# Epsilon as a third triple of the variance aggregation, and four matmuls on zeros at other tiles

**Trace summary.** The page is one execution under the profiler, slowest core; times in us unless marked ns, Lnnn a source line. Parts: engine busy times, 40 slices in busy tenths (PEclk is TensorE's granted clock), DMA queues, the critical chain, the costliest instruction groups (busy, mean ns, idle before and its releaser), DMA issues.

```text
span 98.6 us, 2428 instructions; the slowest of 8 cores (97.4 to 98.6 us)
## 1 busy us (share of the span) xinstructions
PE 91.4 (93%) x807; PEld 60.8 (62%) x807; DVE 69.0 (70%) x215; ACT 52.7 (53%) x124; POOL 45.0 (46%) x106
## 2 busy tenths in 40 slices
PE   4899899999999999999999799999999999999940
PEld 1332445476768245435345258788789999999940
DVE  3878789988739749989422234994547799886861
ACT  3147663583548727968979487137866800413200
POOL 6505991013897719998897700440242002233240
PEclk9999999999999579999999999999999999999997
DMA  0452765043000000000120000000000000000001
GB/s 0 153 137 82 123 90 75 9 121 125 5 0 8 0 2 4 7 2 0 51 38 0 0 0 0 7 0 0 0 0 0 10 0 0 0 0 7 27 27 53
DMA packets 2787, 2.86 MB, mean 29 GB/s; under 512 B 856, under 2 KB 2232, under 8 KB 2776
## 3 DMA queue, kind: packets, MB, share of 16 engines
q1 hardware_dynamic: 2344, 2.06, 9.1%
q0 software_dynamic: 288, 0.40, 2.0%
q10 hardware_dynamic: 144, 0.26, 0.7%
HBM read 1.64 MB, written 0.26 MB: 19 GB/s over the span
## 4 chain that ended last, share of the span: by engine, by line
PE 63%; POOL 18%; DVE 6%; issue 5%; DMA 3%; ACT 2%; POOLq 1%
POOL scales L470 7%; PE bank_s L1196 5%; POOL probs L487 5%; PE bank_s L1157 4%; POOL nrm L459 3%; PE bank_ctx L1022 3%; PE bank_misc L900 3%; DMA w<-w_in 3%; PE bank_s L822 3%; PE bank_s L1206 3%; PE bank_s L958 2%; PE bank_misc L1196 2%; PE bank_s L1113 2%; PE bank_misc L1142 2%; PE bank_s L1096 2%
## 5 line engine op out<-in xcount | busy, mean ns | idle before, releaser
L577 ACT ACTIVATE probs<-bank_s 128x512 f32<-128x512 f32 x40 | 21.7, 597 | 6.7 <-PE bank_s L1000 3.1
L496 POOL TENSOR_TENSOR rstd<-var_eps,minus_half 128x1 f32<-128x1 f32 x16 | 8.8, 551 | 31.0 <-DVE var_eps L755 30.8
L690 DVE TENSOR_REDUCE row_max<-bank_s 128x4 f32<-128x512 f32 x16 | 10.6, 686 | 2.4 <-PE bank_s L980 2.4
L1022 PE MATMUL bank_ctx<-probs,v_aug 128*9 128x512 f32 (+3 forms) x128 | 11.9, 462 | 0.0
L688 DVE TENSOR_REDUCE row_max<-bank_s 128x1 f32<-128x512 f32 x16 | 10.3, 683 | 1.3 <-PE bank_s L980 1.3
L758 DVE TENSOR_SCALAR xn<-bank_s,mv,rstd 128x128 f32<-128x128 f32 x16 | 6.5, 407 | 2.3 <-POOL rstd L496 2.2
L979 PE MATMUL bank_s<-causal_x,ident_x 64*128 64x256 bf16 (+1 forms) x40 | 8.0, 260 | 0.0
L487 POOL TENSOR_SCALAR_AFFINE_SELECT probs<-probs 128x512 f32<-128x512 f32 x12 | 7.5, 632 | 1.0 <-ACT probs L577 1.0
L470 POOL TENSOR_SCALAR scales<-scales,eps_scaled,nrm 3x1 f32<-3x1 f32 x20 | 6.7, 334 | 1.6
L749 DVE BATCH_NORM_STATS2 stats<-bank_s 128x6 f32<-128x128 f32 x16 | 4.7, 296 | 3.5 <-PE bank_s L1106 2.9
L608 ACT ACTIVATE hid<-bank_s,b 128x128 f32<-128x128 f32 x16 | 4.5, 376 | 4.8 <-PE bank_s L1157 4.8
(11 more groups left out here) (211 smaller groups left out, 231.7 us busy)
## 6 DMA issues: line engine op xcount, KB each, us to landing
wi<-wi_in SPq DMA_DIRECT2D x1, 576.0 KB, 5.4
wabc<-wabc_in SPq DMA_DIRECT2D x1, 384.0 KB, 3.3
qk<-parts SPq DMA_DIRECT2D x6, 64.0 KB
qk<-parts POOLq DMA_DIRECT2D x6, 64.0 KB, 4.2
xT<-xT_in ACTq DMA_DIRECT2D x1, 256.0 KB, 3.6
out<-xn SPq DMA_DIRECT2D x4, 64.0 KB, 1.5
qk<-max_rows SPq DMA_DIRECT2D x12, 2.0 KB
w<-w_in SPq DMA_DIRECT2D x1, 80.0 KB, 3.1
```

What stands on the lines that cost most here:

```text
L496: nc.gpsimd.tensor_tensor(rstd[:, stage, i:i + 1], var_eps[:, stage, i:i + 1], minus_half[:, :], ALU.pow)._wait_ge(s_eps[stage], i + 1).th ...
L577: nc.scalar.activation(prob_tile(n, kind, pp, u), bank_s2[:, k % 3, :], ACT.Exp, scale=SCALE)._wait_ge(s_s2, k + 1).then_inc(s_exp, 1)
L690: best = v.tensor_reduce(row_max[:, n, 0:THIRDS + 1, pp, u], scores.rearrange("p (t c) -> p t c", c=P), AX_X, ALU.max)
L1022: last = mm(bank_ctx[32 * h:32 * h + HD + 1, j * P:SEQ], v_aug[:, j, HPQ * n + h, :], prob_block(n, j, h), start=(j == 0), stop=(j == KEY_ ...
```

**Old kernel.**

| | before |
|---|---|
| time, median of three runs | 100.14 us |
| the profiled execution: its time | 100.14 us |
| its span on the slowest core (core 4) | 98.6 us |
| busy in that span: TensorE, VectorE, ScalarE, GpSimd | 91.4, 69.0, 52.7, 45.0 us |
| cores 0, 1, 6: span, mean granted clock | 97.8, 97.4, 97.5 us, all 1.000 |
| cores 2, 3, 5: span, mean granted clock | 98.3, 97.9, 98.1 us; 0.979, 0.979, 0.980 |
| cores 4, 7: span, mean granted clock | 98.6, 98.4 us; 0.976, 0.976 |
| TensorE busy, core 4, 66 to 94.3 us | 28.3 of 28.3 us |

**Reference program.**

```python
def _layernorm(x, axis=-1, eps=1e-05):
    m = jnp.mean(x, axis=axis, keepdims=True)
    v = jnp.var(x, axis=axis, keepdims=True)
    return (x - m) / jnp.sqrt(v + eps)
...
x = _layernorm(x + _L0_attn_ref(x, ...))   # causal attention, 16 heads of 8, low-rank keys and values
x = _layernorm(x + _L0_ffn_ref(x, ...))    # low-rank MLP with gelu
x = _layernorm(x + _L1_attn_ref(x, ...))   # linear recurrence; its matrices divided by a norm from 10 power steps
x = _layernorm(x + _L1_ffn_ref(x, ...))    # gated MLP with silu, int weights
```

**Patch.** The statistics of a block get a third triple beside the two that `bn_stats` writes: count 0, mean 0 and 128 times epsilon as its sum of squares, set once by two memsets on VectorE at the start. The aggregation reads all three, so its variance has epsilon in it; the 16 additions, their tile and their semaphores are gone, and `root` reads the variance directly. The four matmuls on zeros stand ahead of `s1` tiles 12, 15, 18 and 21, where they stood ahead of 12, 14, 16 and 18.

```diff
-WARM_TILES = (12, 14, 16, 18)
+WARM_TILES = (12, 15, 18, 21)
...
-        stats = sb("stats", [P, 4, BLK, 6])
+        stats = sb("stats", [P, 4, BLK, 9])
...
-                nc.gpsimd.tensor_tensor(rstd[:, stage, i:i + 1], var_eps[:, stage, i:i + 1], minus_half[:, :],
-                                        ALU.pow)._wait_ge(s_eps[stage], i + 1).then_inc(s_root[stage], 1)
+                nc.gpsimd.tensor_tensor(rstd[:, stage, i:i + 1], mv[:, stage, i, 1:2], minus_half[:, :],
+                                        ALU.pow)._wait_ge(s_aggr[stage], i + 1).then_inc(s_root[stage], 1)
...
             v.memset(us[:, :, 0:1], 1.0 / P ** 0.5).then_inc(s_vset, 1)
+            v.memset(stats[:, :, :, 6:8], 0.0).then_inc(s_vset, 1)
+            v.memset(stats[:, :, :, 8:9], P * EPS_LN).then_inc(s_vset, 1)
             v.memset(max_wide[:, :, :, :].rearrange("p q i c -> p (q i c)").bitcast(F32), 0.0).then_inc(s_vset, 1)
...
-                v.bn_stats(stats[:, stage, i, :], BRANCH[stage][i][:, 0:P])._wait_ge(s_y[stage], i + 1).then_inc(s_stats[stage], 1)
+                v.bn_stats(stats[:, stage, i, 0:6], BRANCH[stage][i][:, 0:P])._wait_ge(s_y[stage], i + 1).then_inc(s_stats[stage], 1)
...
+                if (stage, i) == (0, 0):
+                    dve.wait_ge(s_vset, 5)
                 v.bn_aggr(mv[:, stage, i, :], stats[:, stage, i, :])._wait_ge(s_stats[stage], i + 1).then_inc(s_aggr[stage], 1)
-
-            def eps(stage, i):
-                v.tensor_scalar(var_eps[:, stage, i:i + 1], mv[:, stage, i, 1:2], EPS_LN, None, ALU.add)._wait_ge(s_aggr[stage], i + 1).then_inc(s_eps[stage], 1)
...
```

More of the change, by code:

```diff
@@ L208, in build_program @@
         x_b = sb("x_b", [P, BLK, P])
-        stats = sb("stats", [P, 4, BLK, 6])
+        stats = sb("stats", [P, 4, BLK, 9])
         mv = sb("mv", [P, 4, BLK, 2])
-        var_eps = sb("var_eps", [P, 4, BLK])
         rstd = sb("rstd", [P, 4, BLK])
@@ L291, in build_program @@
         s_aggr = [sem(f"norm_{k}_moments_ready") for k in range(4)]
-        s_eps = [sem(f"norm_{k}_variances_ready") for k in range(4)]
         s_root = [sem(f"norm_{k}_inverse_deviations_ready") for k in range(4)]
@@ L792, in _ @@
             last_ctx_recip(1); last_ctx_norm(1); copy_power(1); moments(0, 0); moments(0, 1); aggr(0, 0); aggr(0, 1)
-            eps(0, 0); eps(0, 1); copy_power(2); moments(0, 2); norm(0, 0); moments(0, 3); norm(0, 1); copy_t(0, 0)
-            aggr(0, 2); aggr(0, 3); eps(0, 2); copy_t(0, 1); copy_power(3); eps(0, 3); norm(0, 2); copy_b(0)
+            copy_power(2); moments(0, 2); norm(0, 0); moments(0, 3); norm(0, 1); copy_t(0, 0)
+            aggr(0, 2); aggr(0, 3); copy_t(0, 1); copy_power(3); norm(0, 2); copy_b(0)
@@ L795, in _ @@
             copy_b(1); norm(0, 3); copy_t(0, 2); copy_b(2); copy_t(0, 3); copy_b(3); moments(1, 0); aggr(1, 0)
-            eps(1, 0); norm(1, 0); moments(1, 1); aggr(1, 1); eps(1, 1); moments(1, 2); norm(1, 1); aggr(1, 2)
-            eps(1, 2); moments(1, 3); norm(1, 2); aggr(1, 3); eps(1, 3); add(0, 0); norm(1, 3); add(1, 0); add(0, 1)
+            norm(1, 0); moments(1, 1); aggr(1, 1); moments(1, 2); norm(1, 1); aggr(1, 2)
+            moments(1, 3); norm(1, 2); aggr(1, 3); add(0, 0); norm(1, 3); add(1, 0); add(0, 1)
@@ L798, in _ @@
             add(2, 0); add(1, 1); add(0, 2); add(3, 0); add(2, 1); add(0, 3); add(1, 2); add(4, 0); add(3, 1)
             add(1, 3); add(2, 2); add(5, 0); add(4, 1); add(2, 3); add(3, 2); add(6, 0); add(5, 1); add(3, 3)
-            add(4, 2); moments(2, 0); add(6, 1); aggr(2, 0); add(4, 3); add(5, 2); eps(2, 0); add(7, 1); add(5, 3)
-            add(6, 2); norm(2, 0); moments(2, 1); add(6, 3); add(7, 2); aggr(2, 1); eps(2, 1); add(7, 3); add(8, 2)
-            norm(2, 1); add(8, 3); moments(2, 2); aggr(2, 2); eps(2, 2); product(0); norm(2, 2); moments(2, 3)
@@ L803, in _ @@
-            aggr(2, 3); eps(2, 3); product(1); norm(2, 3); moments(3, 0); aggr(3, 0); eps(3, 0); norm(3, 0)
-            moments(3, 1); aggr(3, 1); eps(3, 1); product(2); norm(3, 1); product(3); moments(3, 2); aggr(3, 2)
-            eps(3, 2); moments(3, 3); aggr(3, 3); eps(3, 3); norm(3, 2); norm(3, 3)
+            add(4, 2); moments(2, 0); add(6, 1); aggr(2, 0); add(4, 3); add(5, 2); add(7, 1); add(5, 3)
+            add(6, 2); norm(2, 0); moments(2, 1); add(6, 3); add(7, 2); aggr(2, 1); add(7, 3); add(8, 2)
@@ L807, in _ @@
+            norm(2, 1); add(8, 3); moments(2, 2); aggr(2, 2); product(0); norm(2, 2); moments(2, 3)
+            aggr(2, 3); product(1); norm(2, 3); moments(3, 0); aggr(3, 0); norm(3, 0)
+            moments(3, 1); aggr(3, 1); product(2); norm(3, 1); product(3); moments(3, 2); aggr(3, 2)
+            moments(3, 3); aggr(3, 3); norm(3, 2); norm(3, 3)
         @block.tensor
```

**Effect.** The kernel now needs 5.8% more time.

| | before | after |
|---|---|---|
| time, median | 100.15 us (4 runs, 99.96 to 100.28) | 105.82 us (4 runs, 105.71 to 105.93) |
| ratio, 95% interval | | 1.0575 [1.0559, 1.059] |
| the profiled execution: its time, its span | 100.14, 98.6 us | 105.79, 104.2 us |
| cores with a mean clock of 0.93, 0.966, about 0.98, in it | 0, 0, 5 | 1, 1, 0 |

A forecast was written before the change was run, and what follows sets the result against it. It took TensorE's clock in the middle, and VectorE and GpSimd chains at the start, first normalisation and end, as bounds. 100.14 - 0.2 (epsilon) - 0.65 (clock) = 99.3 us, range 98.8 to 100.1; with the clock unchanged about 99.9.

The forecast's parts named there:

- The earlier matmuls on zeros stay about evenly spread, so moving them costs nothing: TensorE's score tiles before tile 21: the count stays four, the earlier ones about evenly spread; no cost was entered.
- The strongest way to the other side: the stretch from 24 to 27 us lets the clock fall earlier, 100.7 us: Stretch losing its matmul on zeros: clock falls earlier, on all cores, kernel ends at 100.7 us; chance of slower 0.09.
- One matmul ahead of tile 21 removes the fall of 32 to 36 us: TensorE at about 30.2 us: one more matmul should mostly prevent the later clock fall; six or seven chances in ten.
- That is worth 0.5 to 0.8 us: Slowest core's span: without the clock fall, 98.6 - 97.8 = 0.8 us gained at most; 0.65 us entered the sum.
- Epsilon in the aggregation: 0.38 us off the chain, 0.15 us for memsets, net about -0.2 us: First normalisation and end: additions leave the chain; starting memsets and 0.02 us per aggregation count against; net about -0.2 us.

**Why the prediction was wrong.**

The main cause of the measured 105.82 us: with the matmul on zeros ahead of tile 16 gone, TensorE's clock falls to 1.2 GHz on two or three cores of each of the four executions (in the trace at about 25.5 us on one and 28.3 us on another), and on the core that sets the time it stays there for 13.6 us in a stretch where TensorE is on the chain. From its first score tile to the end of the power iteration that core takes 49.8 us, a core at full clock 43.9 us. With one matmul moved from tile 15 back to tile 16 and everything else of the change kept, the kernel took 99.69 us (six executions, one of them 101.34 us); with the four tiles moved alone in the kernel before it took 101.7 to 106.4 us in five executions, and in two earlier ones 106.19 and 100.02 us. With all four tiles put back and epsilon kept in the aggregation it took 99.76 us.

- *The earlier matmuls on zeros stay about evenly spread, so moving them costs nothing.* This is the step that failed. They are even in tile numbers (12, 15, 18), not in time or in what lies between them. Before, they stood at 21.5, 22.3, 25.5 and 27.8 us on core 4; after, the core that fell had 22.8 and 24.6 us and then none before 28.3 us. Into that gap fall score tiles and the matmuls of the power iteration, in groups of six: one or two columns out, and 128x128. That these are what lets the clock fall is argued from the order of the instructions and was not tested; that the place of the one matmul decides was run both ways: with 16 in place of 15 no core of 48 had a long fall, and with 14 in place of 15, so again none ahead of tile 16, two executions of four were back at 105.1 and 105.3 us (the others 99.1 and 101.0 us).
- *The strongest way to the other side: the stretch from 24 to 27 us lets the clock fall earlier, 100.7 us.* The mechanism was the right one and the size was off by a factor of ten: 0.6 us above before was written, 5.7 us was measured. No working stands beside that 0.6 us; it is about the size of the fall of before, which lasts some 3.5 us and hits cores with room to spare. The fall that came lasts 13.6 us on the slowest core. It was also expected on all cores; it took two or three of eight, and one is enough.
- *One matmul ahead of tile 21 removes the fall of 32 to 36 us.* Right, but for a few cores: 55 of 144 cores had a fall of that size before and 29 of 72 with only epsilon changed, none of 32 after the change, 3 of 72 with a matmul at tile 21 added to the old four, and 1 of 56 with the tiles alone moved; that one, traced, fell at about 32.8 us although its matmul at tile 21 had run at 30.3 us.
- *That is worth 0.5 to 0.8 us.* Mis-sized. With epsilon changed and five matmuls the kernel took 99.60 us, without the one at tile 21 it took 99.76 us: 0.16 us, and by the intervals not clear of zero. The 0.8 us was the difference between the slowest core and the slowest at full clock. But the cores that fell before were the early starters (first score tile at 11.04 to 11.47 us, against 11.86 to 12.18 us of the three that kept their clock), so the fall ate a lead. With five matmuls and no fall the two cores that started last, at 12.64 us, end at 98.0 us and are the slowest.
- *Epsilon in the aggregation: 0.38 us off the chain, 0.15 us for memsets, net about -0.2 us.* Right in kind, a little small: 0.37% with the tiles left alone, 0.2 to 0.5 us by its interval. The memsets took 0.07 us, not 0.15, and the operation behind them was 0.07 us shorter.

The clock falls at different times on different cores of one execution. The Trainium skill says of this in "TensorE: Matmul & The Clock Gate", Part 1, that the chip's watch over TensorE's activity runs freely and does not start anew with the kernel. The trace is compatible with that, since with the same instructions core 1 fell at 25.5 us, core 5 at 28.3 us and six cores not at all, but it does not single that cause out: the cores also start at different times, core 1 its first score tile at 11.41 us and core 5 at 12.72 us. The section says that the clock follows how busy the engine has lately been; the trace agrees only if busy is not read from the profile's busy time, which was 1.95 of 2.00 us just before the fall of core 5.

**What to carry to other kernels.**

A filler matmul is placed by the stretch of work that it covers, so before one is moved, look at what its old place was holding up. The profile of the kernel before, with full clock at 24 to 30 us on every core, did not show it; taking the one matmul away did. On eight cores the price is the slowest core's: a fall on one of them in most executions is the whole time, and the gain from removing a fall is bounded by the next slowest core, which may be slow for another reason (here its start). A change in two independent parts is best timed apart; here epsilon was worth -0.37% and hid behind the tiles' +6%.

**What was not expected of the hardware.**

- A fall does not have one length. One that began at 28.2 to 28.4 us lasted 13.6 us in three traces and about 3.4 us in a fourth (matmuls on zeros at 12, 14, 18 and 21); one that began at 25.5 us lasted 6.8 us; that of 32 us about 3.5 us. What brings the clock back, at 41.9 us or at 32.3 us, was not tested.
- One matmul of 128x512 in bf16, 0.38 us in the trace, decides over 6 us.
- TensorE's busy time gives no warning: in the last window before the fall it was 1.95 of 2 us on the core that fell, and 0.95 of 1 us from 26 to 27 us on core 0 of the same execution, which kept its clock. The granted clock shows the fall once it is there.
- Which core falls near 28.3 us is not evenly spread. In all four traces with that fall it is the core that began its first score tile last, at 12.68 to 12.73 us; the others of those traces, 12.53 us at the latest, did not fall there. A late start alone does not do it: with the matmul ahead of tile 16 a core that began at 12.85 us kept full clock. Why the start matters was not tested, and the fall at 25.5 us was on a core that began at 11.41 us.
- The cores of one execution begin their first score tile up to 1.6 us apart (11.11 to 12.72 us after the change).
